# Two sets of experts in the top-k, and a fixed end for the odd experts' sum in a fused attention and mixture-of-experts layer

## What was changed

The experts are split into a set of 32 and a set of 16. The routing matmuls now put the logits of a set on all 128 partitions, as four quarters of 1024 tokens by 32 experts (the second set's padded with zeros), so tokens are loaded and stored in an order that suits this. Each set is searched by itself with the same 16 rounds over 1024 tokens, its quarters merged in pairs, the two lists sorted in seven stages of compare and exchange, and merged again. The first set is done ahead of the experts. The second set's 47 searches are put between VectorE's work of experts 0 to 18, two or three to an expert, its merges and sort between that of experts 18 to 24, its softmax at experts 26 to 30. Experts 42 to 47 all add into the even array, the odd array is loaded while experts 39 and later run, and only the even array is loaded after the last scatter.

```diff
+SETS = (0, 32, E)
+QUARTER = NT // 4
+SEARCH = CAP // 8 * 3 - 1
+PIECES = [(5 * e + 1) // 2 for e in range(19)] + [SEARCH]
+ODD_END = 42
...
+def array_of(e):
+
+    if e < ODD_END:
+        return e % 2, e // 2
+    return 0, ODD_END // 2 + e - ODD_END
...
-        logits = sc("logits", [P, HALF], F32)
+        logits = sc("logits", [P, 2, QUARTER], F32)
...
+        fin_odd = sc("fin_odd", [P, CHUNKS, FT, D], F32)
         fin = sc("fin", [P, CHUNKS, FT, D], F32)
-        fin_odd = sc("fin_odd", [P, CHUNKS, FT, D], F32)
...
-                    sp.dma_start(dst[:, u], src[u, bass.ds(i * PAIR, PAIR), :].rearrange("(v p) n -> p v n", p=P)
+                    sp.dma_start(dst[:, u], src[u].rearrange("(v r) n -> r v n", v=2)[i * P:(i + 1) * P]
...
-            sp.wait_ge(s["top_conv"], 1)
-            sp.dma_start(up_v[:, 0, :], top_v[64:64 + E, :]).then_inc(s["top_moved"], 16)
-            sp.dma_start(up_v[:, 1, :], top_f[64:64 + E, :]).then_inc(s["top_moved"], 16)
...
-            for side in range(2):
-                sp.wait_ge(scattered[side], 16 * (E // 2))
+            sp.wait_ge(scattered[1], 16 * (ODD_END // 2))
             for c in range(CHUNKS):
-                for side, dst in enumerate((fin, fin_odd)):
-                    sp.dma_start(dst[:, c], sum_rows(acc_of[side], c)).then_inc(acc_loaded[c], 16)
+                sp.wait_ge(s["h_ready"], 2 * (E - WBUF + LOW + c // 2) + 2)
+                sp.dma_start(fin_odd[:, c], sum_rows(acc_of[1], c)).then_inc(odd_loaded[c], 16)
+            sp.wait_ge(scattered[0], 16 * (E - ODD_END // 2))
+            for c in range(CHUNKS):
+                sp.dma_start(fin[:, c], sum_rows(acc_of[0], c)).then_inc(acc_loaded[c], 16)
             for c in range(CHUNKS):
                 sp.wait_ge(s["fin_done"], c + 1)
                 if c == CHUNKS - 1:
...
-                side = w % 2
-                wait(pool, scattered[side], 16 * (e // 2))
+                side, earlier = array_of(e)
+                wait(pool, scattered[side], 16 * earlier)
                 nc.gpsimd.indirect_dma_start(
                     out=acc_of[side], out_offset=bass.IndirectOffsetOnAxis(ap=idx_s[:, w % NBUF, :], axis=0),
                     in_=y_sb[:, w % NBUF], in_offset=None, compute_op=ALU.add).then_inc(scattered[side], 16)
...
-            SB = 8
-            for w in range(SB):
-                scatter(w, w, True)
-            for i in range(1, E // SB - 1):
-                for w in range(SB):
-                    scatter(SB * i + w, w, True)
-            for w in range(SB):
-                scatter(E - SB + w, w, w + GAHEAD < SB)
+            for e in range(E):
+                if e == 26:
+                    largest(1)
+                if e == 29:
+                    total(1)
+                scatter(e, e % NIDX, e + GAHEAD < E)
 
             for c in range(CHUNKS):
-                pool.wait_ge(acc_loaded[c], 32)
+                pool.wait_ge(odd_loaded[c], 16)
+                pool.wait_ge(acc_loaded[c], 16)
                 nc.gpsimd.tensor_tensor(fin[:, c], fin[:, c], fin_odd[:, c], ALU.add).then_inc(s["fin_added"], 1)
 
 
...
-            act.wait_ge(s["wexp"], 1)
-            nc.scalar.activation(pexp[:, :], pick_d[:, :], ACT.Exp).then_inc(s["wexp"], 1)
+            def weights(x):
+                act.wait_ge(s["wexp"], 2 * x + 1)
+                nc.scalar.activation(pexp[:, SETS[x]:SETS[x + 1]], pick_d[:, SETS[x]:SETS[x + 1]], ACT.Exp
+                                     ).then_inc(s["wexp"], 1)
+
+            weights(0)
...
+            for e in range(E):
+                gelus(e, e % NBUF)
+                if e == 28:
+                    weights(1)
...
-            dve.wait_ge(s["lg_copied"], 2 * PAIRS + 1)
-            lg = logits[0:64 + E, :]
...
+            dve.wait_ge(s["lg_copied"], 2 * PAIRS)
+            steps = [0]
+
+            def settled():
+                dve.wait_ge(s["top_step"], steps[0])
+
+            def search(x, k):
+
+                r, kind = k // 3, k % 3
+                lg = logits[:, x]
+                tv, ti = top_v[:, x, 8 * r:8 * r + 8], top_i[:, x, 8 * r:8 * r + 8]
+                settled()
+                if kind == 0:
+                    V.max(tv, lg).then_inc(s["top_step"], 1)
+                elif kind == 1:
+                    V.max_index(ti, tv, lg).then_inc(s["top_step"], 1)
+                else:
                     V.match_replace(lg, tv, lg, NEG).then_inc(s["top_step"], 1)
...
+            def places(x):
+
+                settled()
+                V.tensor_copy(rev[:, 0, :], top_v[:, x, ::-1]).then_inc(s["top_step"], 1)
+                V.tensor_copy(top_f[:, x], top_i[:, x]).then_inc(s["top_step"], 1)
+                steps[0] += 2
+                settled()
+                V.tensor_scalar(top_f[:, x], top_f[:, x], quarter0[:, 0:1], None, ALU.add).then_inc(s["top_step"], 1)
+                steps[0] += 1
+                settled()
+                V.tensor_copy(rev[:, 1, :], top_f[:, x, ::-1]).then_inc(s["top_conv"], 1)
+
...
+            def pick_pairs(x, bank):
+                dve.wait_ge(s["top_turned"], 3 * x + 1)
+                V.tensor_copy(tr[:, :, :, :].rearrange("p n q e -> p (n q e)"), bank).then_inc(s["top_read"], 1)
+                dve.wait_ge(s["top_read"], 3 * x + 1)
+                av, ai, bv, bi = tr[:, 0, 0::2], tr[:, 1, 0::2], tr[:, 2, 1::2], tr[:, 3, 1::2]
...
+            def sort_stage(st):
+
+                h = 64 >> st
+                src, dst = sorts[:, st % 2], sorts[:, (st + 1) % 2]
+                av, bv = (src[:, 0].rearrange("p (n w h) -> p n w h", w=2, h=h)[:, :, w] for w in range(2))
+                ai, bi = (src[:, 1].rearrange("p (n w h) -> p n w h", w=2, h=h)[:, :, w] for w in range(2))
+                ov, pv = (dst[:, 0].rearrange("p (n w h) -> p n w h", w=2, h=h)[:, :, w] for w in range(2))
+                oi, pi = (dst[:, 1].rearrange("p (n w h) -> p n w h", w=2, h=h)[:, :, w] for w in range(2))
+                m, d, e, x, y, z = (b[:, :].rearrange("p (n h) -> p n h", h=h)
+                                    for b in (sort_m, sort_d, sort_e, sort_x, sort_y, sort_z))
+                settled()
+                V.tensor_tensor(d, ai, bi, ALU.subtract).then_inc(s["top_step"], 1)
+                V.tensor_tensor(m, av, bv, ALU.is_gt).then_inc(s["top_step"], 1)
+                V.tensor_tensor(e, av, bv, ALU.is_equal).then_inc(s["top_step"], 1)
+                steps[0] += 3
+                V.tensor_tensor(ov, av, bv, ALU.max).then_inc(s["top_step"], 1)
+                dve.wait_ge(s["top_step"], steps[0])
+                V.tensor_tensor(x, m, d, ALU.mult).then_inc(s["top_step"], 1)
+                V.scalar_tensor_tensor(y, d, 0.0, e, ALU.min, ALU.mult).then_inc(s["top_step"], 1)
+                steps[0] += 3
+                V.tensor_tensor(pv, av, bv, ALU.min).then_inc(s["top_step"], 1)
+                dve.wait_ge(s["top_step"], steps[0])
+                V.tensor_tensor(z, x, y, ALU.add).then_inc(s["top_step"], 1)
+                steps[0] += 2
+                settled()
+                V.tensor_tensor(oi, bi, z, ALU.add).then_inc(s["top_step"], 1)
+                V.tensor_tensor(pi, ai, z, ALU.subtract).then_inc(s["top_step"], 1)
+                steps[0] += 2
+
+            def turn_round():
+                settled()
+                V.tensor_copy(turned_s[:, :, :], sorts[:, 1, :, ::-1]).then_inc(s["top_conv"], 1)
...
+            for k in range(SEARCH):
+                search(0, k)
+            places(0)
+            pick_pairs(0, ps[:, 0, :])
+            take_pairs(0, ps[:, 1, :])
+            for st in range(7):
+                sort_stage(st)
+            turn_round()
+            pick_last(0, ps[:, 2, :])
+            settled()
...
+            below_largest(0)
+            gates(0)
+
+            def second_set(e):
+
+                bank = ps[:, 6 + (e - 1) % 2, :]
+                if e < 19:
+                    for k in range(PIECES[e], PIECES[e + 1]):
+                        search(1, k)
+                if e == 18:
+                    places(1)
+                if e == 19:
+                    pick_pairs(1, bank)
+                if e == 20:
+                    take_pairs(1, bank)
+                    sort_stage(0)
+                if e in (21, 22, 23):
+                    sort_stage(2 * e - 41)
+                    sort_stage(2 * e - 40)
+                if e == 23:
+                    turn_round()
+                if e == 24:
+                    pick_last(1, bank)
+                    settled()
+                if e == 28:
+                    below_largest(1)
+                if e == 30:
+                    gates(1)
...
-                if not (isinstance(e, int) and e < NBUF):
-                    dve.wait_ge(scattered[n % 2], 16 * (e // 2 - 1))
+                if e >= NBUF:
+                    side, earlier = array_of(e - NBUF)
+                    dve.wait_ge(scattered[side], 16 * earlier + 16)
...
+                second_set(e)
...
```

(164 more changed lines are left out.)

38 lines of the change are left out of this document (11 added, 27 removed).

## What the kernel has to compute

```python
x = layernorm(x + attention(x))
xf = x.reshape(-1, 256)                  # 4096 tokens
logits = xf @ Wr.T                       # 48 experts
vals, idx = top_k(logits.T, 128)         # per expert, over 4096 tokens
w = softmax(vals, axis=-1)
xg = xf[idx]
h = gelu(einsum('ecd,esdm->ecsm', xg, W1) + b1[:, None])
y = einsum('ecsm,esmk->ecsk', h, W2) + b2[:, None]
y = y.reshape(48, 128, 256) * w[..., None]
out = zeros_like(xf).at[idx.reshape(-1)].add(y.reshape(-1, 256))
return layernorm(x + out)
```

## Baseline

| what | value |
|---|---|
| time, median of three runs | 1587.45 us (1586.42 to 1588.65) |
| the profiled execution's own time | 1589.7 us |
| its span in the profile | 1587.7 us |
| busy: TensorE, VectorE, ScalarE, GpSimd | 1360.3, 1074.2, 743.5, 242.9 us |
| 1160.0 to 1271.3 us (search): TensorE, VectorE busy | 0.0, 109.7 us |
| 1282.7 to 1543.0 us (experts): TensorE, VectorE busy | 259.7, 89.3 us |
| 1552.7 to 1587.7 us (end): VectorE, GpSimd busy | 21.8, 18.8 us |

### Profiler output for the unedited kernel

One profiled execution on the slowest core, in us unless ns is written; L12 is line 12 of the kernel. 1 busy time (PEld: TensorE's weight loads), 2 busy tenths in 40 slices (PEclk: granted clock), 3 DMA queues, 4 the chain that ended last, 5 costly groups with the idle time before them and its releaser, 6 DMA issues.

```text
span 1587.7 us, 30602 instructions
## 1 busy us (share of the span) xinstructions
PE 1360.3 (86%) x12032; PEld 658.1 (41%) x12032; DVE 1074.2 (68%) x3162; ACT 743.5 (47%) x1204; POOL 242.9 (15%) x294
## 2 busy tenths in 40 slices
PE   6999999999999999999999999997910079999990
PEld 4554333333333333333333333323800069999980
DVE  4478778778777877887877787731889923333335
ACT  2433565565555555555555555574410034444444
POOL 3323000000000000000000000001400034444435
PEclk9999999999999999999999999998955579999995
DMA  5876523023323023023122100002786039899868
GB/s 167 253 251 220 136 84 95 9 80 99 101 85 97 13 79 78 31 79 74 35 78 68 42 6 6 9 5 72 229 315 215 0 116 257 232 251 260 229 167 324
DMA packets 157167, 196.35 MB, mean 124 GB/s; under 512 B 29440, under 2 KB 117504, under 8 KB 155936
## 3 DMA queue, kind: packets, MB, share of 16 engines
q1 hardware_dynamic: 147808, 181.81, 37.2%
q0 software_dynamic: 9216, 12.59, 3.9%
HBM read 149.75 MB, written 48.75 MB: 125 GB/s over the span
## 4 chain that ended last, share of the span: by engine, by line
PE 71%; DVE 15%; ACT 6%; DMA 3%; issue 2%; SPq 2%; POOL 1%; ACTq 0%; DVEq 0%; POOLq 0%
PE banks L1336 15%; PE banks L1325 14%; PE banks L1283 13%; PE banks L1511 12%; PE banks L1297 5%; ACT probs L756 5%; DVE dump L930 4%; PE banks L1526 3%; DVE top_i L1070 2%; DVE top_v L1067 2%; PE banks L1257 2%; DVE logits L1074 2%; DVE mpart L934 2%; PE banks L1444 1%; PE banks L1348 1%
## 5 line engine op out<-in xcount | busy, mean ns | idle before, releaser
L756 ACT ACTIVATE probs<-banks 128x1024 f32<-128x1024 f32 (+3 forms) x640 | 538.3, 893 | 412.5 <-PE banks L1297 319.2
L930 DVE CUSTOM_DVE_ANT_0 dump<-banks,bq 128x512 f32<-128x512 f32 (+3 forms) x896 | 520.7, 631 | 145.3 <-PE banks L1325 143.3
L1325 PE MATMUL banks<-K,Q 96*128 96x512 bf16 (+3 forms) x1280 | 435.9, 351 | 15.9 <-DVE mpart L930 5.0
L1283 PE MATMUL banks<-Q,K 99*128 99x512 bf16 (+3 forms) x1280 | 402.4, 349 | 14.6 <-ACT probs L756 11.5
L1336 PE MATMUL banks<-probs,Vs 128*32 128x512 f32 (+3 forms) x2560 | 300.0, 541 | 0.2 <-ACT probs L756 0.2
L1325 PEld LDWEIGHTS banks<-K,Q 96*128 96x128 bf16 x1280 | 123.9, 97 | 317.7 <-DVE mpart L930 148.0
L934 DVE TENSOR_REDUCE mpart<-banks 128x1 f32<-128x512 f32 (+3 forms) x384 | 189.5, 551 | 53.6 <-PE banks L1325 53.1
L1511 PE MATMUL banks<-xgT,w 128*128 128x128 f32 x1536 | 195.3, 286 | 1.2 <-DVE xgT L1129 1.2
L1283 PEld LDWEIGHTS banks<-Q,K 99*128 99x128 bf16 x1280 | 121.3, 98 | 176.6 <-ACT probs L756 106.7
L1511 PEld LDWEIGHTS banks<-xgT,w 128*128 128x128 f32 x1536 | 186.2, 198 | 9.6 <-issue 9.6
L815 ACT ACTIVATE hid<-banks,b_c 128x128 f32<-128x128 f32 x384 | 109.8, 368 | 151.8 <-PE banks L1511 151.8
(11 more groups left out here) (138 smaller groups left out, 1075.8 us busy)
## 6 DMA issues: line engine op xcount, KB each, us to landing
w<-L_ffn_W SPq DMA_DIRECT2D x48, 1024.0 KB, 6.3
bq<-bias_wide SPq DMA_DIRECT2D x8, 2048.0 KB, 8.2
w<-L_ffn_W SPq DMA_DIRECT2D x48, 256.0 KB, 9.6
v_groups<-v_st SPq DMA_DIRECT2D x8, 1024.0 KB, 8.0
Vs<-v_groups SPq DMA_DIRECT2D x8, 1024.0 KB, 5.6
q_split<-parts SPq DMA_DIRECT2D x48, 128.0 KB
k_split<-parts SPq DMA_DIRECT2D x48, 128.0 KB
Q<-q_split SPq DMA_DIRECT2D x32, 192.0 KB, 3.0
```

The lines of the kernel that those rows point to most:

```text
L756: nc.scalar.activation(probs[:, kt % 2, half, :, q0:QB], ps[:, 2 * half:2 * half + 2, q0:QB], ACT.Exp).then_inc(s["exp_done"], 1)
L930: V.tensor_tensor_reduce(out=dump[:, place, 0:width], in0=bank[:, 0:width], in1=bq_of[p][:, h, col:col + width][:, ::-1], scale=1.0, scala ...
L1283: last = mm(ps[:, h, q0:QB], lhsT=Ks[p][0:ROWS + MROWS, h, kt * P:(kt + 1) * P], rhs=Qs[p][0:ROWS + MROWS, h, qb * QB + q0:(qb + 1) * QB], ...
L1325: mm(ring_bank(g, (t, h))[:, 0:(hi - lo) * P], lhsT=Qs[p][0:ROWS, h, i * P:(i + 1) * P], rhs=Ks[p][0:ROWS, h, lo * P:hi * P], start=True, ...
```

## Expected

The prediction took VectorE alone to bound the kernel where the change acts, with TensorE idle during the search. Its terms, -50 + 14 + 4 + 5 + 2 = -25 us, gave 1562 us, range 1550 to 1574.

## On the chip

The kernel now needs 1.4% less time.

The changed kernel takes 1564.95 us (median of four runs, 1564.52 to 1566.3) against 1586.93 us: a ratio of 0.9864, with a 95% interval of 0.9847 to 0.9881, or 22 us less.

The account below looks back on a forecast made before the run.

Parts of the forecast that it names:

- a search of half the length: First set's search ahead of the experts: falls from about 111.5 us to about 61, saving 50 us on the path.
- merges and sort: Between last search and first indices: two merges, ten more transposes, seven sort stages of about 1.6 us; plus 14 us.
- routing: Routing stage, bound by TensorE: four times as many matmuls, of half the columns and four side by side; plus 4 us.
- experts: Expert phase: three search pieces overrun VectorE's 3.15 us wait, mostly caught up; with second-set transposes and softmax plus 5 us.
- end: After the last experts: first load saves about 1.5 us, scatters into one array cost 3 us; net plus 2 us.
- The line: End: experts 46 and 47 add into one array, so one scatter must land before the next starts; plus 3 us.
- the first load saves about 1.5 us: At the end of the kernel: the first load was to save about 1.5 us.
- The feared way to be slower: Through 24 experts: overfilled VectorE starves TensorE, its clock drops, sort stages take twice as long; 1600 us, slower given 0.03.

## Looking back

### Why the prediction was nearly right in sum and wrong at the end

The forecast was 1562 us, from 1550 to 1574, by a sum of -50 (a search of half the length) + 14 (merges and sort) + 4 (routing) + 5 (experts) + 2 (end). The kernel took 1564.95 us. That the sum came out so close is in part luck: routing, merges and experts were put 7 us too high in all, the end 10 us too low.

**The main cause of the gain** is the one forecast: ahead of the experts VectorE alone ran, TensorE was idle, and the search there fell from 111.5 to 61.3 us, because its operations cost 1.22 us on 1024 numbers and 2.29 on 2048. With the new top-k and the old end the kernel took 1554.88 us, 33 us less than before; with the second set's work also ahead of the experts it took 1642.97 us, so the gain stands on hiding that work, some 80 us of it at a price of 1.9.

**Merges and sort**, forecast at 14 us, cost 13.1. Reading a chain by the spacing of its starts, not by durations, was sound, and a stage, put at 1.6 us, took 1.59. But that size was reached with four waits of 0.3 us and some overlapped operations, while the profile has two starts that come 0.25 us behind the one before and eight that come 0.13 to 0.14 us behind.

**Routing**, forecast at 4 us, cost nothing. The chain of waits puts the routing of 512 tokens at 1.00 us in the kernel before and at 1.01 in the changed one:

```profile
1120.87 1.00 PE banks L1464 x8
```

```profile
1120.98 1.01 PE banks L1613 x32
```

Four times the matmuls, of half the columns and four side by side, take the same time. The forecast charged for the higher count without a row that showed a cost.

**The experts**, forecast at 5 us, cost 2.8, and only in part by the path forecast. It said that three search operations in one expert run over VectorE's idle 3.15 us and that some of the lateness reaches TensorE, and added something for the second set's transposes and softmax. Through the 19 experts with searches TensorE kept the steps that it had before, but for the first. Of the 2.8 us, 2.0 came from the transposes, in three experts where TensorE turns the second set's lists and waits for VectorE, and 0.8 from the first expert, where the granted clock read 0.57 in place of 0.67.

**The end** is the step that failed: forecast at +2 us, it cost 12.2, of which 4.6 lie in the line of scatters, 4.7 in the early load of the odd array and 2.9 in the last stretch. Three parts of the step were wrong.

- The line was put at 3 us: one scatter that must land before the next one starts. But the last three results came 2.24 us apart, while a scatter into the same array started 4.5 us after the one before, so the lateness of expert 46's scatter was handed on to that of 47. With the odd array closed at expert 42 but loaded only after the last scatter, the last load started 8.7 us after the last result, against 4.1 in the kernel before: 4.6 us for the line by itself.
- The early load was charged nothing for what it does to the scatters, without a reason. Beside it the scatters of experts 43 and 44 took 7.1 and 4.8 us from issue to landing; without it both took 3.7. (That of expert 42, with the last weights beside it, took 6.6 and 6.5.) As each scatter waits for the one before, the delay was handed on to the last: 13.4 us in place of 8.7. The profile lists the scatters and the load as two queues on the same 16 DMA engines. The Trainium skill's DMA: Bandwidth & Descriptors (Queues, rings and completion order) has each DMA engine take turns between the queues that have work for it, a packet at a time; the longer landings beside the load agree with that, but do not show that nothing else was shared.
- It was forecast that "the first load saves about 1.5 us". It saved nothing: the first addition came 5.1 us after the first transfer was issued, against 5.2 us in the kernel before. And with half the bytes to wait for, GpSimd added without a pause, and VectorE's small operations waited for it, 2.2 us for one on 4 numbers a partition. Halving GpSimd's additions halved that wait to 1.1 us. The last stretch took 38.3 us, where the kernel before took 35.4 and 34.5 in two profiles; there GpSimd waited at least 0.2 us for a load ahead of every addition but one, and the same operation took 0.16 us each time. The Trainium skill's SBUF — State Buffer (Who interferes with whom) has a VectorE instruction with two SBUF inputs contend with a GpSimd instruction that reads SBUF for a shared port pair, which is an exclusive lock; these waits agree. With the old order of loads and the new top-k the stretch took 38.2 us too, two of these operations being held, so the early load is not needed for its length. Why the loads left wider gaps between the additions in the kernel before stays open.

The changed end alone, on the kernel before, made it slower by 0.94% (0.63 to 1.24), at 1601.92 us: it was a loss under a gain, and the total hid it.

The feared way to be slower, VectorE overfilled through 24 experts and TensorE's granted clock down, did not come: the granted clock read 0.98 there during the search and 1.00 during the merges and the sort.

### What to carry to other kernels

Work of an engine that waits in every step of a later phase can be nearly free there (here some 80 us for 1.9), if the pieces fit its idle time per step or the lateness is caught up in the next, and if the first part that the phase needs can be made ready alone; read both from the spacing of starts. When several writers are lined up behind one target near the end, count the whole line, and price a large transfer that starts beside a line in which each waits for the one before (here 4.7 us). Split a change of two parts before calling it good: here one part gave 33 us and the other took 10 back.

### What the runs showed of the hardware that was not expected

A VectorE operation of 0.16 us took 2.17 us beside GpSimd's additions of 2.30 us and 1.10 us beside those of 1.25 us, while `BATCH_NORM_STATS2` took 1.40 us with or without them. Where GpSimd's additions had gaps of 0.2 us between them, the same operation took 0.16 us. A scatter with an add of 128 rows took 3.7 us from issue to landing with no load beside it and 7.1 us beside a load of 4 MB; in the kernel before, beside the loads of the experts' weights, the medians of the two arrays were 8.5 and 8.7 us. In the routing 32 matmul instructions of 128 columns of data, four side by side on 32 output columns of the array each, took 1.01 us; 8 of 256 columns, two side by side on 48 output columns each, took 1.00 us for the same tokens.
